# A graph layer on one core: the first tiles regrouped, the third turned in two parts, W3 on another queue

## The edit

- `XG`: the 11 tiles of v0 go in groups of 3, 4 and 4, where they went in groups of 4, 4 and 3.
- `SPLIT`: A's third tile too is turned and copied in two parts.
- `order`: all eight openings with W2 stand ahead of A's first tile, where six did; six openings with W1 follow the first tile, where five did; two with W1 follow the second tile, where three with W1 and two with W2 did. (An opening is two matmuls in the trace.)
- the load of W3 is issued by SyncE behind its two loads of x, where ScalarE issued it behind its own two.

```diff
-SPLIT = 2
+SPLIT = 3
...
-        XB = 4
-        XG = [(a, min(a + XB, T)) for a in range(0, T, XB)]
-        assert len(XG) == 3
+        XG = [(0, 3), (3, 7), (7, T)]
+        assert T - 7 <= 4
+        group_of = [i for i, (a, b) in enumerate(XG) for _ in range(a, b)]
...
-        order = [(t, -1, 0) for t in range(6)]
+        order = [(t, -1, 0) for t in range(OPEN)]
         begun = [0] * OPEN
         for t in range(T):
             order.append((t, 0 if t < OPEN else -1, T))
             if t == 0:
-                order += [(T + i, -1, 0) for i in range(5)]
+                order += [(T + i, -1, 0) for i in range(6)]
             if t == 1:
-                order += [(T + i, -1, 0) for i in range(5, OPEN)]
-                order += [(i, -1, 0) for i in range(6, OPEN)]
+                order += [(T + i, -1, 0) for i in range(6, OPEN)]
...
             for dst, src in x_dmas[:G // 2]:
                 sp.dma_start(dst, src).then_inc(x_in, 16)
+            sp.dma_start(w_sb[:, 2, :], w3).then_inc(w3_in, 16)
             sp.wait_ge(x_pad_ready, 1)
...
             for dst, src in x_dmas[G // 2:]:
                 act.dma_start(dst, src).then_inc(x_in, 16)
-            act.dma_start(w_sb[:, 2, :], w3).then_inc(w3_in, 16)
...
-            assert LEAD == SPLIT
-            for t in range(SPLIT):
+            for t in range(LEAD):
                 for k in range(len(HALVES)):
                     store_part(t, k)
                     load_right(t + AHEAD_RIGHT, k)
...
             for n in range(2 * T):
+                if n + LEAD < SPLIT:
+                    for k in range(len(HALVES)):
+                        store_part(n + LEAD, k)
+                elif n + LEAD < T:
+                    store_at(n + LEAD)
                 if n + LEAD < T:
-                    store_at(n + LEAD)
...
-                            pe.wait_ge(v0_ready, s // XB + 1)
+                            pe.wait_ge(v0_ready, group_of[s] + 1)
```

## The program it belongs to

```python
x = normal(1354, 128); adj = bernoulli(0.00295421, (1354, 1354)) as float32; W1, W2, W3: 128 x 128
A2 = A @ A
A3 = A2 @ A
f1 = A @ x @ W1
f2 = A2 @ x @ W2
f3 = A3 @ x @ W3
y = x + (f1 + f2 + f3) / 3.0
out = (y - mean(y)) / sqrt(var(y) + 1e-5)      # over the last axis
```

## Baseline

| | |
|---|---|
| time, median of 3 | 66.77 us (66.55 to 66.85) |
| profiled execution, its own time | 66.58 us |
| its span | 64.8 us |
| TensorE (PE) busy | 58.3 us, 90% |
| VectorE (DVE) busy | 51.0 us, 79% |
| ScalarE (ACT) busy | 37.2 us, 57% |
| GpSimd (POOL) busy | 22.8 us, 35% |
| mean granted TensorE clock | 0.989 of full speed |
| read from HBM, written | 8.22 MB, 0.69 MB |

### One profiled run, no edit

The page is one execution under the profiler, slowest core; times in us unless marked ns, Lnnn a source line. Parts: engine busy times, 40 slices in busy tenths (PEclk is TensorE's granted clock), DMA queues, the critical chain, the costliest instruction groups (busy, mean ns, idle before and its releaser), DMA issues.

```text
span 64.8 us, 1314 instructions
## 1 busy us (share of the span) xinstructions
PE 58.3 (90%) x452; PEld 53.9 (83%) x452; DVE 51.0 (79%) x116; ACT 37.2 (57%) x75; POOL 22.8 (35%) x46
## 2 busy tenths in 40 slices
PE   2999999999999999999999999999999999999000
PEld 0335897999899999999999999999999999899000
DVE  3750949999999799999776968399978788878930
ACT  0620068485888958888923999289956861221200
POOL 4703002900221122221250102877403557646630
PEclk9999999999999999999999999999999999999995
DMA  0799999999999999100000000000000000330704
GB/s 0 238 267 294 326 364 322 373 373 333 332 379 373 374 372 340 36 0 10 0 5 0 0 0 0 0 0 0 10 0 0 0 0 4 77 81 0 172 15 95
DMA packets 9403, 9.01 MB, mean 139 GB/s; under 512 B 1128, under 2 KB 9364, under 8 KB 9396
## 3 DMA queue, kind: packets, MB, share of 16 engines
q1 hardware_dynamic: 4596, 4.51, 22.4%
q10 hardware_dynamic: 4544, 4.20, 20.7%
q0 software_dynamic: 256, 0.21, 1.1%
HBM read 8.22 MB, written 0.69 MB: 138 GB/s over the span
## 4 chain that ended last, share of the span: by engine, by line
PE 58%; DVE 22%; ACT 7%; issue 5%; POOL 2%; POOLq 1%
PE bank L606 46%; PE bank L557 7%; DVE a_turned L412 5%; DVE stats L484 4%; ACT std L366 4%; DVE y_sb L479 3%; DVE moments L488 3%; DVE a_turned L416 2%; DVE rstd L459 2%; PE bank L566 2%; ACT a_t L301 2%; PE bank L592 2%; PE bank L573 2%; DVE v_even L422 1%; POOL y_sb L289 1%
## 5 line engine op out<-in xcount | busy, mean ns | idle before, releaser
L606 PE MATMUL bank<-v_even,a_t 128*128 128x256 f32 x242 | 31.9, 286 | 0.4 <-ACT a_t L307 0.3
L606 PEld LDWEIGHTS bank<-v_even,a_t 128*128 128x128 f32 x242 | 29.8, 191 | 1.2 <-ACT a_t L307 0.5
L606 PE MATMUL bank<-v_odd,a_t 128*128 128x256 f32 x121 | 16.6, 285 | 0.0
L606 PEld LDWEIGHTS bank<-v_odd,a_t 128*128 128x128 f32 x121 | 15.3, 192 | 0.0
L416 DVE STREAM_TRANSPOSE a_turned<-a_nat 128x1408 f32<-128x1408 f32 x9 | 14.6, 1625 | 0.4 <-DMA a_nat<-in_adj_dram 0.4
L301 ACT ACTIVATE a_t<-a_turned 128x1408 fp32r<-128x1408 f32 x9 | 12.4, 1381 | 3.5 <-DVE a_turned L416 3.5
L285 POOL TENSOR_TENSOR v_odd<-u_sb,v_odd 128x128 fp32r<-128x128 f32 x11 | 5.1, 462 | 17.9 <-ACT v_odd L349 17.9
L440 DVE TENSOR_REDUCE u_sb<-bank 128x128 f32<-128x256 f32 x22 | 8.5, 407 | 3.5 <-PE bank L606 3.5
L289 POOL TENSOR_SCALAR y_sb<-y_sb,moments,rstd 128x128 f32<-128x128 f32 x9 | 7.1, 794 | 6.6 <-DVE rstd L459 6.6
L314 ACT ACTIVATE low_out<-a_nat 128x704 bf16<-128x704 uint16 x12 | 9.4, 782 | 0.2
L445 DVE TENSOR_REDUCE low_sum<-a_nat 128x1 f32<-128x704 uint16 x10 | 8.4, 876 | 0.0
(11 more groups left out here) (37 smaller groups left out, 39.4 us busy)
## 6 DMA issues: line engine op xcount, KB each, us to landing
a_nat<-in_adj_dram SPq DMA_DIRECT2D x18, 176.0 KB, 8.8
a_nat<-in_adj_dram ACTq DMA_DIRECT2D x9, 176.0 KB, 8.2
a_nat<-in_adj_dram ACTq DMA_DIRECT2D x9, 149.0 KB, 9.4
a_nat<-in_adj_dram SPq DMA_DIRECT2D x4, 132.0 KB, 11.3
x_sb<-in_x_dram SPq DMA_DIRECT2D x2, 176.0 KB, 3.3
a_nat<-in_adj_dram ACTq DMA_DIRECT2D x2, 132.0 KB, 7.5
out_dram<-y_sb SPq DMA_DIRECT2D x4, 64.0 KB, 1.7
out_dram<-y_sb ACTq DMA_DIRECT2D x4, 64.0 KB, 1.9
```

What stands on the lines that cost most here:

```text
L606: mm = nc.tensor.matmul(ps, a_t[:, t, s, :], v[p][:, s, :, :].rearrange("p h f -> p (h f)"), start=(p == 2 and s == 0), stop=(s == T - 1), ...
```

## On the chip

The kernel now needs 1.2% more time.

The changed kernel takes 67.50 us (67.35 to 67.57) against 66.67 us (66.55 to 66.85) before: a ratio of 1.0119, with an interval of 1.0086 to 1.0152. The forecast was 66.57 us and no clear change; the kernel became slower. The granted TensorE clock was 1.0 in the profiled execution of the changed kernel and 0.989 in that of the kernel before, so the clock explains nothing of it.

A forecast was written before the change was run, and what follows sets the result against it. TensorE was taken to bound the kernel from about 5.6 us on. Reaching the third tile about 0.4 us earlier, partly lost again by the seventh, left 0.2 us as likeliest gain: 66.57 us, range 66.2 to 66.95.

The forecast's parts named there:

- a possible gain: At the seventh tile: ScalarE's earlier A loads might bring its data 0.2 us sooner, leaving 0.3 us of gain.
- The strongest way to slower: SyncE's A loads behind W3 land 0.4 us later; seventh tile starts at about 25.3, kernel takes 67.1 us; slower had chance 0.10.
- The pauses to be won: TensorE's waits before A's first tile (0.27 us) and third tile go; it reaches the third about 0.4 us earlier.
- What takes it back: Fourth tile starts near 18.5 instead of 18.77; waiting for the seventh's data leaves 0.05 to 0.1 us if data come as before.

## Review

### Why the prediction was wrong

**The main cause.** Moving W3's load from ScalarE to SyncE let ScalarE issue its loads of A 0.51 us earlier (1.78 instead of 2.29 us) and made SyncE issue its own 0.47 us later (2.63 instead of 2.16 us). With ScalarE 0.85 us in front, A's tiles, each made of two loads from either queue, are complete 0.7 to 2.1 us later up to the seventh. The sixth, complete at 20.69 us instead of 18.64, makes TensorE start it 1.09 us later, and from the seventh on nothing is regained. With the move alone the kernel took 67.68 us against 66.71 us; the change without the move took 66.75 us. ScalarE's head start, called the lead, is what matters in the move: with W3 left on SyncE's queue and ScalarE's loads held back to 2.26 us, so that the lead is 0.37 us, the kernel took 66.66 us; with W3 on GpSimd's queue and a lead of 0.38 us it took 66.88 us, and with one small extra load that lengthens this lead to 0.70 us 67.54 us.

**The step that failed.** The forecast added up the pauses that TensorE would save and then asked whether the data of the seventh tile would hold it up. Of A's data it said that they "arrive at the pace of the DMA queues, which the change hardly touches: W3 only moves from one queue to the other". It counted W3 as bytes that go the same way in either queue, and ScalarE's earlier loads as a possible gain (data 0.2 us sooner); they are half of the harm, for holding them back alone took the loss away. In the list of issues the move is two shifts of about half a microsecond, in opposite directions, at the moment when both queues start on A. By 10 us the changed kernel had moved 2.31 MB instead of 2.52 MB, and SyncE's queue, which carries the larger half of each tile (352 KB, ScalarE's 325 KB), 1.07 MB instead of 1.27.

**The strongest way to slower.** The forecast gave it: SyncE's A loads behind W3 land later by their 0.4 us of issue, the seventh tile starts at about 25.3 us and the kernel takes 67.1 us. The kind of harm was right and the size was not. It passed the 0.4 us of issue on one for one; the seventh tile started at 26.01 us, 1.06 us later than before, and TensorE's wait stood in front of the sixth. And it blamed SyncE's delay alone, while SyncE starting at 2.63 us did no harm once ScalarE started at 2.26 us.

**The pauses to be won.** The forecast put TensorE's arrival at the third tile 0.4 us earlier. Without the move of W3 the third tile started at 15.60 us instead of 16.91, 1.31 us earlier. The term was mis-sized because it took the listed end of a group of openings, 11.20 us, for the time when TensorE could go on. In the run without the move the first tile's first matmul starts 0.03 us after the last opening starts (11.19 and 11.16 us). In the kernel before it starts 0.55 us after it (11.47 and 10.92 us), so TensorE stood still there for about 0.51 us, not 0.27. By the same count it stood still for 0.20 us before the second tile, where the forecast had nothing, and for 0.34 us before the third, where it had 0.16. The three make 1.05 us. Without the move the v0 matmuls also began 0.21 us earlier (6.96 instead of 7.17 us).

**What takes it back.** This part held. The forecast said that the fourth tile comes only a little earlier and that nearly all of the gain is lost in front of the seventh. Without the move of W3 TensorE waited 0.77 us for the fourth tile and started it at 18.28 instead of 18.77 us. With W3 on GpSimd's queue the seventh tile started at 24.87 us, against 24.95 us before: 0.08 us is left of 1.07 us at the third tile (15.84 instead of 16.91 us). So the regrouping, the split and the new order by themselves make no difference that can be measured, ratio 1.0019 (0.9993 to 1.0046).

**What is ruled out.** It was not late x: with the rest of x issued ahead of W3, x was complete at 5.62 us with all its rows and the kernel took 67.70 us. It was not a collision with GpSimd's small loads of A's last rows: issued 2.8 us earlier in the changed kernel they left it at 67.66 us, and issued 2.7 us later in the kernel before they left that at 66.47 us. It was not the clock, granted at 1.0 in the profiled execution of the changed kernel; with the move alone, the execution with a clock of 1.0 took 67.36 us.

**How the lead reaches the tiles.** The queue that starts behind stays behind. With W3 on SyncE's queue, this queue had moved 1.07 MB by 10 us in the changed kernel and 1.17 MB with the lead cut to 0.37 us; with W3 on GpSimd's queue it had moved 1.16 MB with a lead of 0.38 us and 1.03 MB with one of 0.70 us. By 18 us the two large queues stand as follows (q10 is ScalarE's, q1 SyncE's; packets, MB, share of the 16 engines), in the changed kernel:

```profile
q10 hardware_dynamic: 2534, 2.49, 47.7%
q1 hardware_dynamic: 2544, 2.50, 45.1%
```

and in the kernel before:

```profile
q1 hardware_dynamic: 2586, 2.67, 47.6%
q10 hardware_dynamic: 2573, 2.44, 44.3%
```

The loads that were issued up to the sixth tile hold 2.59 MB in SyncE's queue and 2.32 in ScalarE's; before the move they held 2.53 and 2.39. So by the count of bytes both queues in the kernel before were through with them by 18 us; in the changed kernel ScalarE's was and SyncE's was not. A tile needs both halves, and the half that comes early wins nothing.

The Trainium skill, page "DMA: Bandwidth & Descriptors", section "Queues, rings and completion order", says that each DMA engine takes turns between the queues that have work for it, a packet at a time. The traces agree as far as the counts go: between 10 and 20 us the changed kernel's two queues had 1414 and 1418 packets, those of the kernel before 1420 and 1418. By that rule neither queue is favoured, and one that starts behind catches up only when the other runs dry.

**What stays open.** The last microsecond in front of the sixth tile is another matter. In the changed kernel 63 of its 64 increments had come by 19.68 us, and the last came alone at 20.69; in the kernel before the last two came at 18.62 and 18.64 us. At 18.32 us one packet of 16 KB started on the queue that the profile calls instruction, and it took 1.16 us. From the DMA view of 18 to 19 us of the changed kernel:

```profile
q8 instruction: 1, 0.02, 7.2%
```

In the kernel before this packet started at 18.74 us, when the sixth tile was complete, and there the seventh tile has the stragglers (20.45, 20.90, 21.36 and 21.72 us). Every run has this packet, from 17.54 to 19.47 us, and straggling increments from the sixth or the seventh tile on. That the DMA engine of this packet is the one that straggles fits, but the trace does not name the engines and no run moved the packet. A straggler on the sixth tile does not cost by itself: without the move of W3 it came too, at 19.77 us, early enough for VectorE, and nothing was lost. With the long lead the rest of the tile was already 0.8 us later. Nor do these runs say where between 0.38 and 0.70 us of lead the loss sets in.

### What to carry to other kernels

Where a tile is put together from loads of two queues, the time at which each queue issues its first load of the tile stream is part of the design: read both off the timeline before and after moving any load, however small, for the move shifts two streams in opposite directions. Price a change in front of such a stream by the next tile whose data are only just in time, since an earlier arrival of TensorE is waited away there and a later one of the data goes through to the end in full. And find TensorE's pauses from the start of the last matmul of one group to the start of the next group, beside a place where it does not wait, for the listed duration of a group holds the tail of its last matmul. Where two loads count on one semaphore, do not read from the profile which of them came last; compare the bytes that each queue has moved with what its loads hold.

### What the runs showed of the hardware

The size of the effect was not expected: 0.32 us of later issue on one queue, with 5 KB more of data, took the kernel from 66.88 to 67.54 us, and holding the other queue's loads back by 0.48 us (2.26 instead of 1.78 us) took it from 67.50 to 66.66 us, though both large queues then started on A no earlier than in the changed kernel. The DMA engines were as busy in the changed kernel as before (their share is above nine tenths in both from 3 us on), but moved less: 203 GB/s instead of 293 between 5 and 6 us, and 280 instead of 353 between 8 and 9 us, while from 10 to 20 us both moved 3.5 MB. And one of the 64 increments that complete a tile can come alone, a microsecond behind the 63 others (20.69 and 19.68 us on the sixth tile of the changed kernel).
